# Cross-attention and a top-2 expert layer on one core: the first 17 expert tiles get a table of their own, made before the last batch is routed

## The edit

The counts of the first six batches are taken while the last batch is in attention, and VectorE makes a first table of 17 tiles from them, in four pieces between the steps of that batch. An expert gives as many tiles as it has full ones in six batches, so that 17 exist for any input. SyncE starts to load these tiles once the first six batches are scattered and the seventh is through attention. The post-processing, the router and the scatter of the last batch move into the expert stage: TensorE, ScalarE and VectorE take their steps of it in tiles 1 to 8, and GpSimd takes its part ahead of the results of tile 4. The second table, of up to 24 tiles, is made by VectorE in tiles 8 to 11, and SyncE waits for it and for the last scatters after tile 16. Since `X_ps` is now in use by the last batch, the transposed hidden rows have one PSUM bank (`M0`) instead of two, and the transpose of a tile waits until the eviction of the tile before is done. The exponential of the router gap moves from ScalarE to GpSimd, as a power of e. The transposed input rows (`xT`) are evicted by VectorE, as before. 39 tiles are computed, as before; the loop over eight tiles is run twice, not three times. `dve_table` is the old table code cut into four parts, with a few small operations added for what the early tiles have taken.

```diff
-FIRST = RING + (TILES - 1) % RING
-GROUPS = (TILES - 1) // RING
+EARLY = B - 2
+TAKEN = -(-(EARLY * S * TOP - E * (P - 1)) // P)
+LATER = 3 * RING
+LOOPS = 2
+GROUPS = (TAKEN - 1) // RING
+assert (TAKEN - 1) % RING == 0 and TAKEN + LATER >= TILES
...
                     load_weights(sp, (i, c - 1, 2))
 
             load_weights(sp, E - 1)
-            sp.wait_ge(table, TABLE_STEPS)
-            for q in range(2):
-                sp.wait_ge(scattered[q], 64 + 64 * B // 2)
-
             def load_tile(t):
                 q = mod(t, RING)
                 held(sp, (y_out[q], part_of(t, RING, 16, 0)))
                 row = sp.value_load(row_at[0:1, bass.ds(lin(t, 1, 0), 1)], min_val=0, max_val=(E * REGION + SPARE * P) - P)
                 sp.dma_start(xt[q], sorted_rows[bass.ds(row, P), :]).then_inc(xt_in[q], 16)
-
+                if t == TAKEN - 1:
+                    sp.wait_ge(table[1], TABLE_STEPS[1])
+                    for q in range(2):
+                        sp.wait_ge(scattered[q], 64 + 64 * B // 2)
+
+            sp.wait_ge(table[0], TABLE_STEPS[0])
+            sp.wait_ge(pv_done, UNITS * (B - 1))
+            for q in range(2):
+                sp.wait_ge(scattered[q], 64 + 64 * EARLY // 2)
             tiles(sp, load_tile)
 
             for q in range(RING):
...
+            nc.gpsimd.tensor_tensor(egap[:], e_base[:], dgap[:], ALU.pow).then_inc(egap_done, 1)
 
         def pool_weights(p, m):
...
                 pool_router(p, m)
                 pool_weights(p, m)
-            if last:
-
-                pool_scatter(p, m, range(0, 1))
-                pool_rstd3(p, b)
-                pool_scatter(p, m, range(1, QT))
...
-            pool_router(p, 7)
-            pool_weights(p, 7)
-            pool_scatter(p, 7)
 
             def send(t):
+                if t == 0:
+                    pool_rstd3(p, 7)
+                if t == 4:
+                    pool_router(p, 7)
+                    pool_weights(p, 7)
+                    pool_scatter(p, 7)
 
                 q = mod(t, RING)
...
+        def dve_table(v, later, part):
+            done_ = table[later]
+            size = (TAKEN, LATER)[later]
+            at = (0, TAKEN)[later]
+
+            def chain(ins):
+                step[later] += 1
+                ins.then_inc(done_, 1)
+                v.wait_ge(done_, step[later])
+
+            fill_at = tab[:, T_FILL:T_POW].unsqueeze(1).to_broadcast([P, E, B * S // P])
+            if part == 0:
+                v.wait_ge(counted, later + 1)
+                chain(nc.vector.tensor_copy(counts[:], (M0, X_ps)[later][:, 0:E]))
+                if later:
+                    chain(nc.vector.scalar_tensor_tensor(out=rest[:], in0=taken[:], scalar=-float(P), in1=counts[:],
+                                                         op0=ALU.mult, op1=ALU.add))
+                    chain(nc.vector.tensor_tensor(fills[:], rest[:].unsqueeze(2).to_broadcast([P, E, B * S // P]), fill_at, ALU.is_gt))
+                    nc.vector.tensor_tensor(ends[:, 0:E], counts[:], tab[:, T_BASE:T_BASE + E], ALU.add)
+                else:
+                    chain(nc.vector.tensor_scalar(rest[:], counts[:], -float(P), None, ALU.add))
...
+                chain(nc.vector.tensor_tensor(passed[:, 0:size, :], tab[:, T_TILE:T_TILE + size].unsqueeze(2).to_broadcast([P, size, E]),
+                                              cum[:, 0:E].unsqueeze(1).to_broadcast([P, size, E]), ALU.is_ge))
...
+                nc.vector.tensor_copy(group_at[:, g0:g0 + g], grouped[:, 0:g])
+                chain(nc.vector.tensor_reduce(start[:, 0:size], start_terms[:, 0:size, :], AX.X, ALU.add))
+                nc.vector.scalar_tensor_tensor(out=row_at[:, at:at + size], in0=start[:, 0:size], scalar=offset[:, 0:1],
+                                               in1=tab[:, T_ROWS:T_ROWS + size], op0=ALU.add, op1=ALU.add).then_inc(done_, 1)
+                assert step[later] + 1 == TABLE_STEPS[later], step
+
         def dve_body(v, b, first=False, last=False, ahead=True):
             n, m, f = after(b, 1), after(b, -1), after(b, 2)
...
             dve_split(v, b)
+            if last:
+                dve_table(v, 0, 0)
             dve_max(v, b, 2)
+            if last:
+                dve_table(v, 0, 1)
+                dve_table(v, 0, 2)
...
+                dve_table(v, 0, 3)
             if not last:
...
+                if t == 2:
+                    dve_x2(v, 7)
+                if t == 3:
+                    dve_xf(v, 7)
+                if t == 5:
+                    dve_top(v, 7)
+                if t == 7:
+                    dve_place(v, 7)
+                if t == 8:
+                    dve_table(v, 1, 0)
+                if t == 9:
+                    dve_table(v, 1, 1)
+                if t == 10:
+                    dve_table(v, 1, 2)
+                if t == 11:
+                    dve_table(v, 1, 3)
...
-        def act_gap(s, m):
-            s.wait_ge(dist_done, lin(m, 2, 2))
-
-            nc.scalar.activation(egap[:], dgap[:], ACT.Exp).then_inc(egap_done, 1)
...
-            act_oT(s, 7)
-            act_xf(s, 7)
-            act_gap(s, 7)
+            nc.scalar.activation(warm[:], neghalf[:, 0:1], ACT.Silu)
 
             def gate_step(t):
...
+                if t == 1:
+                    act_oT(s, 7)
+                if t == 4:
+                    act_xf(s, 7)
...
+            if last:
+                t_.wait_ge(before_done, 2 * EARLY)
+                nc.tensor.matmul(M0[:, 0:E], ones[:], before[:], start=True, stop=True).then_inc(counted, 1)
...
-            for step in range(5):
-                pe_post(t_, 7, step)
-            t_.wait_ge(before_done, 2 * B)
-            nc.tensor.matmul(X_ps[:, 0:E], ones[:], before[:], start=True, stop=True).then_inc(counted, 1)
-
             def expert_of(t):
...
-                wait(t_, hT_lo_set, lin(t, 1, -1))
+                wait(t_, hT_lo_set, lin(t, 1, 0))
                 for c in range(HC):
-                    ins = nc.tensor.transpose(HT_ps[q][0:HP, c * P:(c + 1) * P], hid[q][:, c * HP:(c + 1) * HP], eye[:])
+                    ins = nc.tensor.transpose(HT_ps[0:HP, c * P:(c + 1) * P], hid[q][:, c * HP:(c + 1) * HP], eye[:])
                 ins.then_inc(hT_pe, 1)
...
                     ins = nc.tensor.matmul(Y_ps[:, 0:D], hT_lo[q][:, c * P:(c + 1) * P], piece[:, 0:D], start=False, stop=(c == HC - 1))
                 ins.then_inc(y_pe, 1)
...
-                    elif t == TILES - 1:
-                        experts.update(zip(range(t - RING, t), group(GROUPS - 1)))
-                        experts[t] = expert_of(t)
-                elif t[1] == FIRST:
-                    experts.update(zip(range(FIRST - RING, FIRST), group((t[0], 0, 1))))
-                    experts.update(zip(range(FIRST, FIRST + RING), group((t[0], 1, 1))))
+                    if t == 0:
+                        experts[0] = expert_of(0)
+                    elif t < TAKEN and t % RING == 1:
+                        experts.update(zip(range(t, t + RING), group(t // RING)))
+                    elif t == TAKEN + LOOPS * RING:
+                        experts.update(zip(range(t - RING, t + RING), group(GROUPS + LOOPS - 1) + group(GROUPS + LOOPS)))
+                elif t[1] == TAKEN:
...
+                    pe_post(t_, 7, (1, 2, 4, 5, 7).index(t))
+                if t == 8:
+                    t_.wait_ge(before_done, 2 * B)
+                    nc.tensor.matmul(X_ps[:, 0:E], ones[:], before[:], start=True, stop=True).then_inc(counted, 1)
 
             tiles(t_, tile)
```

More of the change, by code:

```diff
@@ L1 @@
 from contextlib import ExitStack
+import math
 import numpy as np
@@ L41 @@
 BIG = 1e30
-T_IOTA, T_BASE, T_TRI, T_TILE, T_ROWS, T_FILL, T_POW, TAB = np.cumsum(
-    [0, E, E + 1, (E + 1) * E, TILES, TILES, B * S // P, RING]).tolist()
+T_IOTA, T_BASE, T_FROM, T_TRI, T_TILE, T_ROWS, T_FILL, T_POW, TAB = np.cumsum(
+    [0, E, E + 1, E + 1, (E + 1) * E, LATER, LATER, B * S // P, RING]).tolist()
 COLS = ["ln_x_g", "ln_x_b", "ln_l_g", "ln_l_b", "qn_g", "kn_g"]
@@ L186, in build @@
         jump = sb("jump", [P, E])
[L187 to L195, removed]
+        rest = sb("rest", [P, E])
+        cap = sb("cap", [P, E + 1])
+        taken = sb("taken", [P, E])
+        passed = sb("passed", [P, LATER, E])
+        expert = sb("expert", [P, LATER])
+        start_terms = sb("start_terms", [P, LATER, E])
+        start = sb("start", [P, LATER])
+        row_at = sb("row_at", [P, TAKEN + LATER], I32)
+        expert_at = sb("expert_at", [P, 1], I32)
+        digits = sb("digits", [P, LATER])
+        grouped = sb("grouped", [P, LATER // RING])
+        group_at = sb("group_at", [P, GROUPS + LATER // RING], I32)
+        e_base = sb("e_base", [P, QT])
+        warm = sb("warm", [P, 1])
         w1_in = sb("w1_in", [P, 2 * HID])
@@ L233, in build @@
         U_ps = [Ta[:, 0:HID], Tb[:, 0:HID]]
-        HT_ps = [M0, X_ps]
+        HT_ps = M0
         Y_ps, XT_ps = O_ps[:, 0:2 * D], M1[:, 0:P]
```

(91 more changed lines are left out.)

## What the kernel has to compute

```python
# x: 8 x 256 x 128, context: 8 x 512 x 96
x = x + cross_attention(ctx, layernorm(x))          # 2 heads of 64, keys: context and x
xs = layernorm(x)                                   # 2048 rows of 128
d2 = |xs|^2 + |centroid|^2 - 2 * xs @ centroid.T    # 8 experts
w, sel = top_k(sqrt(max(d2, 1e-12)), 2)             # the two farthest
w = softmax(w)
for e in range(8):                                  # H = 342
    h = silu(xs @ Wg[e] + bg[e]) * (xs @ W1[e] + b1[e])
    out += we[:, e:e+1] * (h @ W2[e] + b2[e])
x = x + out
```

## Where the time went without the edit

| | |
|---|---|
| median of 3 runs | 358.96 us (354.76 to 361.08) |
| profiled execution | 356.75 us, span 354.8 us, mean granted TensorE clock 0.906 |
| PE busy | 282.7 us (80%) |
| DVE busy | 225.5 us (64%) |
| ACT busy | 158.6 us (45%) |
| POOL busy | 169.8 us (48%) |
| chain that ended last | PE 62%, issue 11%, DVE 8%, POOL 7%, DMA 5%, SPq 3%, ACT 2% |
| first tile's transpose on TensorE | at 225.96 us |

### One profiled run, no edit

One profiled execution on the slowest core, in us unless ns is written; L12 is line 12 of the kernel. 1 busy time (PEld: TensorE's weight loads), 2 busy tenths in 40 slices (PEclk: granted clock), 3 DMA queues, 4 the chain that ended last, 5 costly groups with the idle time before them and its releaser, 6 DMA issues.

```text
span 354.8 us, 6959 instructions
## 1 busy us (share of the span) xinstructions
PE 282.7 (80%) x1689; PEld 221.6 (62%) x1690; DVE 225.5 (64%) x740; ACT 158.6 (45%) x367; POOL 169.8 (48%) x233
## 2 busy tenths in 40 slices
PE   0879989999999999999988730399989899898300
PEld 0536667677676777767766520298979789697200
DVE  4447576877968778687675436167757657675213
ACT  0516657476574764655655301035534535444100
POOL 4781503678476684665725367014433424344312
PEclk9989999999999998999999955589989989999755
DMA  5920402205022050120300000111221212111083
GB/s 159 276 45 3 136 1 60 79 20 148 2 77 89 15 151 0 43 88 17 116 0 32 0 31 23 48 27 41 54 52 47 52 46 52 48 50 32 3 240 115
DMA packets 24026, 22.32 MB, mean 63 GB/s; under 512 B 7354, under 2 KB 20532, under 8 KB 24000
## 3 DMA queue, kind: packets, MB, share of 16 engines
q1 hardware_dynamic: 21344, 16.72, 16.7%
q0 software_dynamic: 2656, 5.30, 5.0%
HBM read 15.66 MB, written 6.80 MB: 63 GB/s over the span
## 4 chain that ended last, share of the span: by engine, by line
PE 62%; issue 11%; DVE 8%; POOL 7%; DMA 5%; SPq 3%; ACT 2%; DVEq 0%; POOLq 0%
PE S_ps L1144 8%; PE O_ps L1308 7%; PE S_ps L1289 6%; PE O_ps L1167 6%; PE M L1123 4%; PE M L1117 3%; PE Ta L1153 3%; PE Tb L1157 3%; PE S_ps L1145 3%; PE Tb L1289 3%; PE Ta L1289 3%; PE O_ps L1309 2%; PE M L1298 2%; DMA kvq<-results 2%; PE X_ps L1298 2%
## 5 line engine op out<-in xcount | busy, mean ns | idle before, releaser
L567 POOL DMA_INDIRECT results<-kvq x39 | 38.3, 983 | 76.8 <-DVE kvq L909 76.8
L967 ACT ACTIVATE prob<-sm,negmax 128x768 f32<-128x768 f32 x32 | 30.0, 938 | 49.9 <-DVE negmax L652 49.9
L1167 PEld LDWEIGHTS O_ps<-kvq,pT 128*128 128x128 f32 x384 | 45.3, 191 | 8.6 <-issue 8.6
L1167 PE MATMUL O_ps<-kvq,pT 128*128 128x64 f32 x384 | 49.5, 279 | 0.2 <-ACT pT L976 0.2
L652 DVE CUSTOM_DVE_ANT_0 sm<-S_ps,mbias,nrq 128x768 f32<-128x768 f32 x32 | 32.5, 1014 | 20.5 <-issue 11.1
L1072 ACT ACTIVATE pT<-S_ps 128x342 f32<-128x342 f32 x39 | 17.8, 457 | 53.7 <-PE Ta L1289 37.4
L478 POOL DMA_INDIRECT sorted_rows<-rows_out,pos x32 | 32.8, 1024 | 14.4 <-POOL rows_out L468 7.2
L1308 PE MATMUL O_ps<-w_parts,hT_hi 115*128 x117 | 34.3, 362 | 3.7 <-DVE kvq L909 3.0
L1144 PE MATMUL S_ps<-kT,qT 64*128 64x512 f32 x64 | 35.7, 637 | 0.9 <-issue 0.2
L1308 PEld LDWEIGHTS O_ps<-w_parts,hT_hi 115*128 115x128 f32 x117 | 23.2, 198 | 9.0 <-issue 7.9
L493 POOL TENSOR_TENSOR rms<-ssf,neghalf 128x8 f32<-128x8 f32 x16 | 27.2, 1698 | 1.3
(11 more groups left out here) (185 smaller groups left out, 730.4 us busy)
## 6 DMA issues: line engine op xcount, KB each, us to landing
w_in<-in_w SPq DMA_DIRECT2D x8, 342.0 KB
w_last<-in_w_last SPq DMA_DIRECT2D x8, 342.0 KB
kvq<-sorted_rows SPq DMA_DIRECT2D x39, 65.0 KB, 1.8
cs<-in_ctx SPq DMA_DIRECT2D x8, 192.0 KB, 4.4
w_in<-in_w SPq DMA_DIRECT2D x8, 172.5 KB
kvq<-results SPq DMA_DIRECT2D x2, 640.0 KB, 5.3
sorted_rows<-pad_row POOLq DMA_DIRECT2D x8, 130.0 KB, 5.7
xs<-in_x SPq DMA_DIRECT2D x8, 128.0 KB, 3.5
```

Source lines behind the costliest of these rows:

```text
L567: nc.gpsimd.indirect_dma_start(out=results[:, :], out_offset=bass.IndirectOffsetOnAxis(ap=xt[q].bitcast(U32)[:, D + 1:ROW], axis=0), in_=y ...
L967: nc.scalar.activation(prob[q][:], sm[q][:], ACT.Exp, bias=negmax[:, q:q + 1], scale=-1.0, accum_out=den[:, u:u + 1]).then_inc(prob_ready, 1)
L1167: ins = nc.tensor.matmul(O_ps[:, u * DH:(u + 1) * DH], pT[q][:, j * P:(j + 1) * P], kvq[par(b)][:, j, D + h * DH:D + (h + 1) * DH], start= ...
```

## On the chip

Change in run time: -3.6%.

| | before | after |
|---|---|---|
| median | 358.99 us (354.4 to 361.12, 10 runs) | 348.45 us (343.63 to 352.51, 10 runs) |
| ratio | | 0.9641, 95% interval 0.9572 to 0.971 |
| span of the traced execution | 354.8 us | 349.2 us |

The kernel is faster by 10.5 us between the medians. The ratio compares only the fast executions of each kernel, those within 1.5% of its fastest (seven of the ten before, five of the ten after), so it is a little lower than the 0.971 of the two medians. Both kernels spread over 7 to 9 us from one execution to the next, with the granted TensorE clock: of the changed kernel, the execution of 343.63 us had a mean clock of 0.932, the one of 352.51 us had 0.896, and the traced one (0.899, 351.08 us) is of the longer ones; the traced execution of the kernel before (0.906, 356.75 us) is of its shorter ones.

What follows compares the result with a forecast made beforehand. The prediction took the expert stage to be held until the last batch was routed, the table made and the scatters landed. Its terms, -20 - 2 - 1 + 5 + 3 + 2 = -13 us from 358.96 us, gave about 346 us, range 338 to 353 us.

Steps and rivals of the forecast that it cites:

- The first tile starts near 206 us and not 226: Start of the expert stage: first load lands while TensorE ends the last batch, so tile 0 starts 20 us earlier.
- the 2 us of small table operations: Last batch: the early table's 3 to 4 us of small VectorE operations between maxima delay it by 2 us.
- A clock that does not fall gives perhaps 2 us back: Gap before the tiles: granted TensorE clock, 0.55 there before, would not fall with the gap filled; perhaps 2 us less.
- VectorE 5 us and TensorE's moved work 2 us: Loaded tiles: VectorE work moved into tiles 1 to 11 costs 5 us beyond free time; TensorE's moved work about 2 us.
- The 0.5 us of free VectorE time per tile: Steady tiles: VectorE has some 0.5 us free per tile, so eleven tiles absorb about 5.5 us of moved work.
- GpSimd's late sends, 3 us: Tile ring: tile 4's result is sent after the last scatter, three tiles late, so ninth to thirteenth loads cost 3 us.
- The single bank costs little: Transposed hidden rows: 0.87 us of slack between eviction and next transpose, used up only by the loaded tiles.
- One loop pass less, 1 us: Loop over the tiles: one pass less saves about 1 us.

Runs made afterwards that it cites:

- a kernel that is the same up to tile 32: The changed kernel with four more unused VectorE multiplications of 192 elements per partition at the end of each of tiles 33 to 36: 347.51 us.

## Review

### Why the kernel became 10.5 us faster, and what the prediction had right and wrong

**The main cause is that the tiles no longer wait for the table, for the landing of the last scatters and for the first load.** With the routing of the last batch ahead of the tiles in both, the kernel took 352.17 us when 17 tiles could start by their own table, and 363.7 us when all tiles waited for both tables and all scatters: 11.5 us. Between the traces it was 11.3 us and between the fastest executions 8.2 us, and both traces had the same fall of the clock in the last batch. TensorE's wait of 11.8 us for the first load is in the second trace alone. Weaving the routing into the tiles as well brings 3.7 us more between the medians (352.17 to 348.45 us), though the ranges overlap. The kernel with nothing overlapped was 4.8 us slower than the one before, and its tiles differed from those before only by the 1.5 us or so of one loop pass, so the single bank, the power of e on GpSimd and the shorter loop give nothing beyond that.

The prediction was 346 us, in a range of 338 to 353 us; the kernel took 348.45 us. Its steps:

- **"The first tile starts near 206 us and not 226": wrong, at 212.6 us in the trace of the change and at 208.4 us in a second one.** The product that ends batch 7's attention came at 212.56 us and not at 202.58 us. This was not the 2 us of small table operations that the prediction counted. The granted clock fell to half at 183.0 us, with TensorE busy without a gap from 180 us to then, and did not come back until 217 us. In a second trace, of a kernel that is the same up to tile 32, it fell at 182.5 us and was back at 199.5 us, and the first tile started at 208.38 us: how late the tile comes depends on how long the clock stays down. With idle matmuls in the waits of the last two batches the clock held, batch 7 ended at 203.08 us, early table and all, tile 0 started at 203.11 us, and the kernel took 340.76 us. TensorE's share of batch 7, from the product that ends batch 6 to the one that ends batch 7, took 19.5 us there, against 18.1 and 19.3 us in the two traces of the kernel before. So the table operations cost 0.2 to 1.4 us, idle matmuls included, and the start of tile 0 moved by 22.9 us.
- **"A clock that does not fall gives perhaps 2 us back": wrong.** It fell elsewhere: in batch 7, and again in TensorE's wait for the load of tile 12. The mean was 0.899 in the trace after and 0.906 before.
- **VectorE 5 us and TensorE's moved work 2 us: right in their sum.** From tile 0's eviction to tile 12's the stage took 27.8 us before. With the later table alone in it, it took 30.2 us; with the routing too, but no stall of the ring, 34.3 us: 6.5 us for both terms together, which no run takes apart. The 0.5 us of free VectorE time per tile also holds: 1.16 us of extra VectorE work in each of four steady tiles made them 0.66 us longer.
- **GpSimd's late sends, 3 us: the right mechanism, too small.** Tile 4's result was ready at 234.7 us and was sent at 244.22 us, behind 9.5 us of routing and scatters, and tile 12's load, into the same ring buffer, came 4.1 us too late. In that wait TensorE's clock fell to 0.5, for 6.8 us. With the four scatters put between the sends the first 12 tiles took 5.4 us less and the kernel 344.18 us, 4.3 us less between the medians. The Trainium skill (GPSIMD Engine Reference, Key points) has GpSimd as the only engine for indirect DMAs; the case agrees as far as it goes, since every scatter and every send of it is issued there, one behind the other.
- **The single bank costs little: right.** With one bank and nothing woven in, the 12 tiles took 28.1 us, against 27.8 us with two.
- **One loop pass less, 1 us: right.** Tiles 12 to 38 take 64.7 to 65.6 us, against 66.3 to 68.1 us in two traces of before.

By the two traces with the clock held in batch 7, of the kernel before (352.1 us) and of the changed kernel with its batches filled (338.5 us), the sum is: first eviction 23.4 us earlier (232.95 to 209.50), tiles 0 to 12 longer by 11.7 us, tiles 12 to 38 shorter by 1.3 us, the end shorter by 0.6 us, together 13.6 us. The prediction's sum of 13 us is close to that of the change without the fall, though the second kernel has the idle matmuls too and the terms differ: the start and the clock gained 23.4 us and not 22, and the loaded tiles cost 11.7 us and not 10. With the fall, which no step of the prediction foresaw, the median came 2.5 us above the forecast.

What stays open is whether the change itself brings the fall. TensorE's sequence up to 183 us is the same in both kernels, and the first matmul that the change adds to the last batch comes at 185.69 us, after the fall; the work moved from ScalarE to GpSimd in the earlier batches was not put back alone. Two traces of the kernel before had no fall there and five traces of kernels with the change or most of it had it, but executions of the kernel before without a trace went down to a mean clock of 0.88, and the changed kernel's went up to 0.932. A difference of about that size holds in either case: the fastest executions differ by 10.8 us (354.4 and 343.63), the slowest by 8.6 us (361.12 and 352.51).

### What to carry to other kernels

When work is routed by a table of counts, counts of a first part of the input can be enough for the first tiles (here six of eight batches gave 17 of 39), and a table of those let the next stage start without a gap. Before work is woven into a running pipeline, look at each in-order engine for what is queued behind it: here a block of 9.5 us on GpSimd stopped a ring of eight buffers for 4.1 us, and with its four scatters spread between the sends the wait was gone. Sum the free time of the busiest engine by tile and price what is put in by that; and look at the granted clock in the stretch ahead of the one that is changed.

### What the runs showed of the hardware that was not expected

- The granted TensorE clock fell from 1.0 to 0.5 (from 2.4 to 1.2 GHz) at 183.0 us, behind 3 us in which TensorE was busy without a gap, and stayed there until 217 us; from 184 to 206 us TensorE was busy for 21.78 of 22 us. In the kernel before, whose matmuls from 174 us up to there stand at the same times to within 0.2 us, it stayed at 1.0. Eight idle matmuls of 256 columns in the waits of the last two batches kept it at 1.0 and took 7.7 us off the kernel's median. The Trainium skill (TensorE: Matmul & The Clock Gate, Part 1: The HAM clock gate) says that "the default state is throttled, and activity releases the throttle". Filling the waits agrees with that; the stay at half under steady work does not, and the measurement decides.
- The spread between executions of one kernel goes with this clock: 343.63 us at 0.932 and 352.51 us at 0.896. The filled kernel had 0.944 to 0.954 and a spread of 1.4 us.
- Some 4 us of small VectorE operations of 0.15 to 0.3 us, put between the row maxima of the last batch, cost at most 1.4 us: with the early table and the idle matmuls in it, batch 7 took TensorE 19.5 us, and 18.1 and 19.3 us in two traces without.
